# Cross-attention and a block-quantised FFN on eight cores: weight sums, filler matmuls and two engine queues reordered, down-projection magnitudes made in PSUM

## The chip, the cores and the metric

One Trainium2 chip, all 8 of its cores. Each core works alone on its own 512 of the 4096 tokens; there is no exchange between cores. The time is the device time of one launch in microseconds (us), that of the slowest core. Each core has five engines with queues of their own: TensorE (PE in the profile; PEld its weight loads), VectorE (DVE), ScalarE (ACT), GpSimd (POOL) and SyncE (SP), which here only issues DMAs. An engine runs its instructions in the order in which they are written, and waits on semaphores.

## The reference

For 4 x 1024 tokens of width 256 and a context of 77 keys per batch entry:

```
x = x + attention(layernorm(x), ctx)        # 16 heads of 16, softmax over 77 keys, biases on q, k, v, o
x = x + ffn(layernorm(x))

ffn:  h = gelu(q(x) @ q(w_fc).T + b_fc)     # 256 -> 1024, exact gelu
      y = q(h) @ q(w_proj).T + b_proj       # 1024 -> 256
q(v): blocks of 32 along the last axis; e = floor(log2(max|v|)) of the block;
      scale = 2**(e - 3);  round(v / scale) * scale
```

Everything is float32 in the reference. After q() the FFN's operands fit into bf16.

## The kernel before

A core has 4 tiles of 128 tokens, named by t = 0 to 3; the attention works on two halves of two tiles each. All instructions are written out by hand: for each engine a list of calls, one after the other, at the end of the engine's block, and each call waits on the semaphores of what it needs. The order of these lists is the order of the work.

The front: x, the context and the attention weights are loaded. VectorE makes LayerNorm's mean and variance per tile (`ln1_stats`, `ln1_moments`, `ln1_add_eps`), GpSimd the inverse root (`root1`), VectorE the normalised tile; TensorE transposes it (`x_transpose`, L474) and projects queries (`q_project`, L486); `keys` (L466) projects the context, and VectorE's `key_pairs` (L1113) and `rest_keys` put the keys into block-diagonal form. `max_scores` (L494) is a bf16 pass that only serves to find each row's maximum, which VectorE's `maxima` (L992) reduces; `max_transpose` (L520) turns the maxima. The exact scores (L537, L551) and ScalarE's exponentials follow, then `main_values`, `main_sums` and the rest parts, `spread_reciprocals` (L603) and VectorE's `reciprocal_sums` (L998) and `normalise` (L1005), and the output projection (`wo_project`, L628).

Meanwhile the FFN weights are quantised. For `w_fc` (n = 0) and `w_proj` (n = 1), in halves f, VectorE takes block maxima (`weight_block_max`, L962), scales them (`weight_scale`, L1065) and cuts them to a power of two (`weight_magnitudes`, L966, through the helper `exponent`). Adding such a magnitude and subtracting it again rounds a weight: GpSimd adds it into a bf16 copy (`round_weights`, L384); VectorE, or for two quarters GpSimd, subtracts it (`lower_weights`, L259), VectorE out of a copy of the magnitudes in PSUM (`place_magnitudes`, L1079). SyncE then has the DMA transpose the rounded weights (wfT, wpT; L284 to L288). Between its roundings GpSimd also adds the attention's output bias to the residual (`bias_x`, L357), and early on it splits the biases into three bf16 parts (`bias_parts`, L362 to L368), which SyncE moves to one row each (`b_rows`) before it loads `w_proj`.

The FFN, per tile t: LayerNorm again (`ln2_...`, `root2`), x rounded by the same add and subtract (GpSimd for t = 0, 1 in `round_x`, VectorE for t = 2, 3, L1046 and L1050), transposed on TensorE (`xq_transpose`, L642), copied by ScalarE (`xq_copy`, L841), `ffn1(t, f)` for the two halves of the hidden layer (L655 adds the bias row, L657 are two weight matmuls), ScalarE's `gelu` (L848), VectorE's block maxima and magnitudes of the hidden tile, rounding by an add (`round_hid`, L237, split between GpSimd and VectorE), transposes (`hq_transpose`, L694), ScalarE's `hq_copy` (L870), and `ffn2` (L702 to L706) into the result. As the hidden tile still holds the added magnitudes there, `ffn2` takes them off again by a small extra matmul (L703) with the column sums of the weights, which `weight_sums` (L668) makes once from wpT with eight matmuls. VectorE adds the residual (`residual2`, y, L1127) and SyncE stores each tile.

`fill` (L459) issues n matmuls of 240 columns on an unused buffer; their results are never read.

## Time and profile before

| | us |
|---|---|
| time, median of 2 runs (67.15 to 67.23) | 67.19 |
| the profiled execution's own time | 67.15 |
| its span, slowest core (core 2); other cores 64.9 to 65.5 | 65.6 |
| last y begins on VectorE, core 2 | 62.93 |

| engine | busy us | share of the span | instructions |
|---|---|---|---|
| TensorE matmul | 53.8 | 82% | 440 |
| VectorE | 45.7 | 70% | 118 |
| GpSimd | 35.1 | 54% | 76 |
| ScalarE | 29.0 | 44% | 64 |

The mean granted TensorE clock of the eight cores is 0.969 to 0.974, and 0.998 on core 5. All rows are of core 2 unless core 5 is named. In a timeline a row is a run of like instructions: start, time until the last one's end, engine, line, operation, output<-inputs, their shapes, xcount, and in brackets the engine's idle time ahead of it with what ended it. Ends of matmuls are modelled, so that a row can reach past the start of the next one.

### The profile page before, as it was taken

What the parts mean: (1) busy time and instruction counts of PE and PEld (TensorE: products, weight loads), DVE (VectorE), ACT (ScalarE), POOL (GpSimd) and SP (SyncE); (2) the same over time, 40 slices, a digit from 0 to 9 for tenths busy, and PEclk for the clock granted to TensorE, in tenths of its full rate; (3) what the DMA queues carried; (4) which work ended last, traced back from release to release, by engine and by line L of the source; (5) the groups of instructions that cost most, each with busy time, mean ns of one, the idle gap of its engine ahead of it and who ended that gap; (6) DMA issues with size and microseconds to landing.
All of it is one profiled execution on the core that took longest, in us unless ns stands there. A gap on an engine that the chain in (4) does not pass through costs nothing.

```text
span 65.6 us, 1592 instructions; the slowest of 8 cores (64.9 to 65.6 us)
## 1 busy us (share of the span) xinstructions
PE 53.8 (82%) x440; PEld 35.3 (54%) x441; DVE 45.7 (70%) x118; ACT 29.0 (44%) x64; POOL 35.1 (54%) x76
## 2 busy tenths in 40 slices
PE   0899994977995999999959998599761998899930
PEld 0333983645674754876847755464241354787810
DVE  2004619689949976999886899757789995996220
ACT  3400004450725593107900597223903549969700
POOL 4914998890000009999999974913500857753000
PEclk9999999999999999999999999999998559999999
DMA  0586999601970000000044008099400000002222
GB/s 0 88 137 177 389 407 252 235 9 40 300 305 10 0 0 0 0 10 5 0 81 79 0 0 160 0 165 84 87 0 0 0 0 0 0 0 80 90 80 80
DMA packets 6632, 5.49 MB, mean 84 GB/s; under 512 B 4692, under 2 KB 5600, under 8 KB 6496
## 3 DMA queue, kind: packets, MB, share of 16 engines
q1 hardware_dynamic: 6312, 5.25, 32.1%
q10 hardware_dynamic: 312, 0.14, 1.4%
q8 instruction: 4, 0.07, 0.4%
q14 instruction: 4, 0.03, 0.2%
HBM read 3.81 MB, written 0.52 MB: 66 GB/s over the span
## 4 chain that ended last, share of the span: by engine, by line
PE 26%; POOL 23%; issue 20%; DVE 11%; ACT 8%; DMA 6%; DVEq 1%; POOLq 0%; ACTq 0%
DMA consts<-const 6%; PE ps L706 5%; POOL wf_q L384 5%; POOL rstd L303 4%; POOL wp_q L384 3%; POOL x_in L357 3%; PE ps L486 3%; PE ps L657 3%; PE ps L694 2%; PE ps L537 2%; ACT prob L829 2%; ACT hqT L870 2%; PE ps L628 2%; PE ps L719 2%; PE ps L655 2%
## 5 line engine op out<-in xcount | busy, mean ns | idle before, releaser
L237 POOL TENSOR_TENSOR hq<-hid,h_mag 128x512 bf16<-128x512 f32 (+1 forms) x7 | 6.1, 894 | 6.1 <-DVE h_mag L966 6.1
L357 POOL TENSOR_TENSOR x_in<-x_in,out_row 128x256 f32<-128x256 f32 x4 | 2.9, 736 | 10.0 <-ACT out_row L833 10.0
L992 DVE TENSOR_REDUCE neg_max<-ps 128x8 bf16<-128x616 f32 x8 | 6.2, 795 | 1.4 <-PE ps L494 1.3
L829 ACT ACTIVATE prob<-ps 128x512 f32<-128x512 f32 x10 | 5.4, 607 | 3.8 <-PE ps L537 3.2
L454 PE MATMUL ps<-idle 128*128 128x512 bf16 x12 | 4.8, 584 | 1.9 <-DVE idle L1136 1.9
L303 POOL TENSOR_TENSOR rstd<-mv,neg_half 128x1 f32<-128x1 f32 (+1 forms) x7 | 4.0, 572 | 4.0 <-DVE mv L1022 3.0
L657 PE MATMUL ps<-wfT,xqT 128*128 128x512 bf16 x16 | 5.7, 442 | 0.1
L962 DVE TENSOR_REDUCE h_mag<-hid 128x16 f32<-128x512 f32 x8 | 5.3, 680 | 0.6 <-ACT hid L848 0.6
L848 ACT ACTIVATE hid<-ps 128x512 f32<-128x512 f32 x8 | 4.7, 600 | 2.2 <-PE ps L657 2.2
L817 ACT ACTIVATE xnT<-ps 128x256 f32<-128x256 f32 x4 | 1.5, 384 | 8.7 <-PE ps L474 8.7
L486 PE MATMUL ps<-xnT,wqT 128*128 128x256 f32 x16 | 4.2, 395 | 1.1 <-ACT xnT L817 1.1
L870 ACT ACTIVATE hqT<-ps 128x512 bf16<-128x512 bf16 x8 | 4.7, 601 | 0.6 <-PE ps L694 0.5
L628 PE MATMUL ps<-woT,attnT 128*128 128x256 f32 x16 | 4.2, 397 | 0.8 <-DVE attnT L1005 0.7
L706 PE MATMUL ps<-wpT,hqT 128*128 128x256 bf16 x32 | 4.6, 272 | 0.2 <-ACT hqT L870 0.2
L972 DVE BATCH_NORM_STATS2 stats<-x_in 128x6 f32<-128x256 f32 x4 | 1.6, 420 | 4.4 <-DMA consts<-const 3.4
L384 POOL TENSOR_TENSOR wf_q<-wf_nat,w_mag 128x512 bf16<-128x512 f32 x4 | 4.1, 1055 | 0.0
L841 ACT ACTIVATE xqT<-ps 128x256 bf16<-128x256 bf16 x4 | 1.5, 383 | 5.8 <-PE ps L642 5.8
L384 POOL TENSOR_TENSOR wp_q<-wp_nat,w_mag 128x512 bf16<-128x512 f32 x4 | 4.1, 1054 | 0.0
L454 PEld LDWEIGHTS ps<-idle 128*128 128x128 bf16 x12 | 1.6, 137 | 4.6 <-issue 4.6
L655 PE MATMUL ps<-b_rows,ones 128*128 128x512 bf16 x7 | 3.1, 444 | 0.8 <-ACT xqT L841 0.8
L486 PEld LDWEIGHTS ps<-xnT,wqT 128*128 128x128 f32 x16 | 2.8, 189 | 1.8 <-issue 1.4
L852 ACT ACTIVATE xc<-x,mv 128x256 f32<-128x256 f32 x4 | 2.0, 506 | 3.9 <-DVE mv L1018 3.9
(130 smaller groups left out, 135.7 us busy)
## 6 DMA issues: line engine op xcount, KB each, us to landing
wf_nat<-w_fc SPq DMA_DIRECT2D x2, 512.0 KB, 7.3
wp_nat<-w_proj SPq DMA_DIRECT2D x1, 1024.0 KB, 6.2
out<-y SPq DMA_DIRECT2D x4, 128.0 KB, 1.9
x_in<-x SPq DMA_DIRECT2D x2, 128.0 KB, 4.6
wkT<-wk SPq DMA_DIRECT2D x1, 256.0 KB, 5.8
wqT<-wq SPq DMA_DIRECT2D x1, 256.0 KB, 6.1
x_in<-x SPq DMA_DIRECT2D x1, 256.0 KB, 6.5
wvT<-wv SPq DMA_DIRECT2D x1, 256.0 KB, 7.2
```

The costliest lines, as they stand in the source:

```text
L237: return engine.tensor_tensor(dst, src, h_mag[:, t, at:at + n].unsqueeze(2).unsqueeze(3).to_broadcast([P, n, HC, HSUB]), ALU.add)
L303: g.tensor_tensor(rstd[:, t:t + n], mv[:, t:t + n, 1], neg_half[:, 0:n], ALU.pow).then_inc(done, 1)
L384: g.tensor_tensor(dst, w, m, ALU.add).then_inc(s_wq, 1)
L454: mm(ps[:, PV0, :], idle[:, 0:P], idle[:, :], start=True, stop=True)
L486: i = mm(ps[:, Q0 + n, 0:HALF], wqT[:, k, n * P:(n + 1) * P], xnT[:, k, half(u)], start=(k == 0), stop=(k == KC - 1))
L628: i = mm(dst, attnT[:, n, tok(t)], woT[:, n, :], start=(n == 0), stop=(n == G - 1))
L657: i = mm(dst, xqT[:, t, k, :], wfT[:, f, k, :], start=False, stop=(k == KC - 1))
L706: i = mm(dst, hqT[:, t, m, :], wpT[:, m, :], start=False, stop=(m == MC - 1))
L829: a(prob[:, x, :, :].rearrange("p g n -> p (g n)"), ps[:, FILL_BANK[x], :], ACT.Exp, scale=DH ** -0.5).then_inc(s_exp, 1)
L870: a(hqT[:, t, f * MC // 2:(f + 1) * MC // 2, :].rearrange("p m n -> p (m n)"), ps_bf[:, HT0 + f, 0:512], ACT.Copy).then_inc(s_hTc, 1)
L962: return v.tensor_reduce(dst, src.rearrange("p (b k) -> p b k", k=BLK), AX.X, ALU.max, apply_absolute_value=True)
L992: v.tensor_reduce(neg_max[:, t, 2 * part:2 * part + 2, 0:2 * G].rearrange("p j (g i) -> p j g i", g=G), ps[:, MAX_BANK[s]:MAX_BANK[s] + 2, ...
```

## The change

Two things change. First, the magnitudes of `w_proj`: block maxima and scaled maxima of n = 1 are kept in a PSUM bank instead of SBUF, the exponent cut reads them there and writes SBUF for GpSimd, and `place_magnitudes(1, f)` becomes the same cut in place, where it had been a copy. `weight_block_max(1, f)` therefore also waits for the eight maxima reductions that use that bank. Second, the lists of calls: on GpSimd the fold copies come first, the bias parts later, and bias additions stand between weight roundings; on TensorE the first filler has 15 matmuls instead of 20, two fillers of 8 and 5 are new around `xq_transpose(2)`, `weight_sums` goes ahead of `ffn1(1,1)`, and some transposes and score passes move; ScalarE's and VectorE's lists are reordered to match. SyncE's list is as before.

Cut to its core (unchanged lines between the pieces left out):

```diff
             # GpSimd
+            folds()
             root1(0, 1)
             sum_selectors()
             root1(1, 1)
-            bias_parts()
             repeated_context()
             root1(2, 2)
+            bias_parts()
+            k_rest_blocks()
             selectors()
-            k_rest_blocks()
-            folds()
+            round_weights(0, 0)
             bias_x(0)
+            round_weights(0, 1)
             bias_x(1)
-            round_weights(0, 0)
+            round_weights(0, 2)
             bias_x(2)
-            round_weights(0, 1)
-            round_weights(0, 2)
             round_weights(0, 3)
...
+            bias_x(3)
             lower_weights(1, 2)
-            lower_weights(1, 3)
-            bias_x(3)
             root2(0)
             root_power(0)
+            lower_weights(1, 3)
             root2(1)
             # TensorE
-            fill(20, 6)
+            fill(15, 6)
             keys(0)
-            keys(1)
             x_transpose(0)
             x_transpose(1)
+            keys(1)
...
             q_project(1, 0)
+            q_project(1, 1)
             max_scores(1, 0)
-            q_project(1, 1)
+            max_scores(1, 1)
             values_inputs()
-            max_scores(1, 1)
...
+            max_scores(3, 1)
             main_values(0)
-            max_scores(3, 1)
             main_sums(0)
             max_transpose(1)
...
             ffn1(1, 0)
+            weight_sums()
             ffn1(1, 1)
-            weight_sums()
+            fill(8, 6)
             xq_transpose(2)
+            fill(5, 6)
             ffn1(2, 0)
             ffn1(2, 1)
+            hq_transpose(0, 0)
             xq_transpose(3)
             added_transpose(0)
-            hq_transpose(0, 0)
             ffn1(3, 0)
             ffn1(3, 1)
+            ffn2(0, 0)
             hq_transpose(0, 1)
-            ffn2(0, 0)
             # ScalarE
+            gelu_table()
             ln2_centre(0)
             ln2_centre(1)
-            gelu_table()
             ln2_divide(0)
+            ln2_divide(1)
             attended_copy(1)
-            ln2_divide(1)
             xq_copy(0)
+            ln2_centre(2)
             xq_copy(1)
             gelu(0, 0)
-            ln2_centre(2)
             gelu(0, 1)
             ln2_centre(3)
             gelu(1, 0)
+            gelu(1, 1)
             xq_copy(2)
-            gelu(1, 1)
             # VectorE
-            def exponent(m):
-                return v.tensor_scalar(m.bitcast(I32), m.bitcast(I32), EXPONENT, HALF_BIT, ALU.bitwise_and, ALU.bitwise_or)
+            def exponent(m, dst=None):
+                return v.tensor_scalar((m if dst is None else dst).bitcast(I32), m.bitcast(I32), EXPONENT, HALF_BIT, ALU.bitwise_and, ALU.bitwise_or)
...
+            raw_mag = (w_mag[0], mag_ps[1])
             def weight_block_max(n, f):
...
+                if n:
+                    dve.wait_ge(s_mx, 8)
-                done["w", n, f] = step(block_max(w_mag[n][:, blocks], (wf_nat, wp_nat)[n][:, cols]))
+                done["w", n, f] = step(block_max(raw_mag[n][:, blocks], (wf_nat, wp_nat)[n][:, cols]))
...
-                exponent(w_mag[n][:, weight_half(f)[0]]).then_inc(s_wmag, 1)
+                exponent(raw_mag[n][:, weight_half(f)[0]], w_mag[n][:, weight_half(f)[0]]).then_inc(s_wmag, 1)
...
-                done["pm", n, f] = step(v.tensor_copy(mag_ps[n][:, part], w_mag[n][:, part]))
+                done["pm", n, f] = step(exponent(mag_ps[1][:, part]) if n else v.tensor_copy(mag_ps[0][:, part], w_mag[0][:, part]))
...
-            key_pairs(kb_bf, KEYS, s_kbb, 1)
             ln1_moments(2)
             ln1_moments(3)
             ln1_add_eps(2, 2)
+            key_pairs(kb_bf, KEYS, s_kbb, 1)
...
+            maxima(3, 1)
             weight_block_max(1, 0)
-            maxima(3, 1)
             weight_scale(1, 0)
+            weight_magnitudes(1, 0)
             weight_block_max(1, 1)
-            weight_magnitudes(1, 0)
-            weight_scale(1, 1)
             reciprocal_sums(0)
             place_magnitudes(0, 0)
             lower_weights(0, 0)
+            weight_scale(1, 1)
+            place_magnitudes(0, 1)
             weight_magnitudes(1, 1)
             lower_weights(0, 1)
-            place_magnitudes(0, 1)
...
-            round_hid(0)
             hid_scale(1, 1)
             hid_magnitudes(1, 1)
+            round_hid(0)
```

Three places of the new order, as the engines see them. On TensorE from `ffn1(1,1)` (L655 with L657) to the first matmul of `ffn1(2,0)`; L668 is `weight_sums`, L642 `xq_transpose(2)`, L459 `fill`. Before:

```order
L655 MATMUL ps<-b_rows,ones 128x512
L657 MATMUL ps<-wfT,xqT 128x512 x2
L668 MATMUL ps<-wpT,fold 128x256 x8
L642 MATMUL ps<-consts,xq 128x128 x2
L655 MATMUL ps<-b_rows,ones 128x512
```

and now:

```order
L668 MATMUL ps<-wpT,fold 128x256 x8
L655 MATMUL ps<-b_rows,ones 128x512
L657 MATMUL ps<-wfT,xqT 128x512 x2
L459 MATMUL ps<-idle 128x240 x8
L642 MATMUL ps<-consts,xq 128x128 x2
L459 MATMUL ps<-idle 128x240 x5
L655 MATMUL ps<-b_rows,ones 128x512
```

The weight sums stand ahead of the last three matmuls of tile 1, and eight and five fills around the transposes.

On TensorE from `ffn1(2,1)` to `ffn1(3,0)`; the first L694 is `hq_transpose(0,0)`, L642 `xq_transpose(3)`, L680 the transposes of tile 0's extra columns. Before:

```order
L655 MATMUL ps<-b_rows,ones 128x512
L657 MATMUL ps<-wfT,xqT 128x512 x2
L642 MATMUL ps<-consts,xq 128x128 x2
L680 MATMUL ps<-consts,hq 128x128
L694 MATMUL ps<-consts,hq 128x128 x4
L655 MATMUL ps<-b_rows,ones 128x512
```

and now:

```order
L655 MATMUL ps<-b_rows,ones 128x512
L657 MATMUL ps<-wfT,xqT 128x512 x2
L694 MATMUL ps<-consts,hq 128x128 x4
L642 MATMUL ps<-consts,xq 128x128 x2
L680 MATMUL ps<-consts,hq 128x128
L655 MATMUL ps<-b_rows,ones 128x512
```

The transposes of the rounded hidden tile 0 now come ahead of those of x's tile 3.

On VectorE behind `round_x(3)` (L1050, and L1052 in the changed file): block maxima of tile 1, then the rounding of tile 0's part (L237), scale and magnitudes of tile 1. Before:

```order
L1050 TENSOR_TENSOR xq<-xn,x_mag 128x8x2x16
L962 TENSOR_REDUCE h_mag<-hid 128x16 x2
L237 TENSOR_TENSOR hq<-hid,h_mag 128x8x4x8
L1097 TENSOR_SCALAR h_mag<-h_mag 128x32
L966 TENSOR_SCALAR h_mag<-h_mag 128x32
L962 TENSOR_REDUCE h_mag<-hid 128x16 x2
```

and now:

```order
L1052 TENSOR_TENSOR xq<-xn,x_mag 128x8x2x16
L964 TENSOR_REDUCE h_mag<-hid 128x16 x2
L1103 TENSOR_SCALAR h_mag<-h_mag 128x32
L968 TENSOR_SCALAR h_mag<-h_mag 128x32
L237 TENSOR_TENSOR hq<-hid,h_mag 128x8x4x8
L964 TENSOR_REDUCE h_mag<-hid 128x16 x2
```

The rounding has moved behind tile 1's scale and magnitudes.

## Rows read from the trace of the kernel before

**Rows 1.** The page, part 2: granted TensorE clock in 40 slices.

```profile
PEclk9999999999999999999999999999998559999999
```

**Rows 2.** List of cores: span, mean granted clock.

```profile
core 2: 65.6 us, clock 0.974
...
core 5: 64.9 us, clock 0.998
```

**Rows 3.** Timeline, TensorE, core 2: start, duration, [idle ahead <- releaser].

```profile
46.31 0.38 PE L655 MATMUL ps<-b_rows,ones 128*128 128x512 bf16 x1
...
47.97 1.03 PE L668 MATMUL ps<-wpT,fold 128*128 128x256 bf16 x8 [0.85 <-DMA wpT<-wp_q]
49.91 0.27 PE L642 MATMUL ps<-consts,xq 128*128 128x128 bf16 x2 [0.91 <-DVE xq L1050]
50.81 0.58 PE L655 MATMUL ps<-b_rows,ones 128*128 128x512 bf16 x1 [0.63 <-ACT xqT L841]
51.19 1.06 PE L657 MATMUL ps<-wfT,xqT 128*128 128x512 bf16 x2
```

**Rows 4.** Timeline, TensorE, core 5.

```profile
50.37 0.38 PE L655 MATMUL ps<-b_rows,ones 128*128 128x512 bf16 x1 [0.62 <-ACT xqT L841]
50.59 0.59 PE L657 MATMUL ps<-wfT,xqT 128*128 128x512 bf16 x2
...
52.18 0.38 PE L694 MATMUL ps<-consts,hq 128*128 128x128 bf16 x4 [0.19 <-POOL hq L237]
```

**Rows 5.** Windows, core 2: stretch, its length, TensorE busy (instructions), granted clock.

```profile
50.81:53.32 2.51, 2.51 (x7) 0.50 0.00 0
```

**Rows 6.** Windows, core 5.

```profile
50.37:51.66 1.29, 1.29 (x6) 1.00 0.00 0
```

**Rows 7.** Timeline, VectorE, core 2, its last instruction.

```profile
62.93 0.42 DVE L1127 TENSOR_TENSOR y<-ps,x 128x256 f32<-128x256 f32 x1 [0.67 <-PE ps L706]
```

**Rows 8.** Timeline, VectorE, core 5, its last instruction.

```profile
62.03 0.42 DVE L1127 TENSOR_TENSOR y<-ps,x 128x256 f32<-128x256 f32 x1 [0.67 <-PE ps L706]
```

**Rows 9.** Timeline, GpSimd, core 2.

```profile
40.19 0.61 POOL L396 TENSOR_TENSOR xn<-xn,x_mag 128x256 f32<-128x256 f32 x1 [1.00 <-DVE x_mag L966]
...
53.74 1.62 POOL L237 TENSOR_TENSOR hq<-hid,h_mag 128x512 bf16<-128x512 f32 x2 [0.80 <-DVE h_mag L966]
```

**Rows 10.** Timeline, TensorE, core 2, ahead of 32 us.

```profile
6.54 2.21 PE L459 MATMUL ps<-idle 128*128 128x240 bf16 x20
...
27.22 0.27 PE L520 MATMUL ps<-consts,neg_max 128*128 128x128 bf16 x2
...
31.76 1.06 PE L603 MATMUL ps<-rsum,spread 128*128 128x128 f32 x8
```

**Rows 11.** Timeline, VectorE, core 2.

```profile
11.13 0.36 DVE L1113 SCALAR_TENSOR_TENSOR kb_bf<-ps,consts 128x154 bf16<-128x154 f32 x1
...
26.28 0.80 DVE L992 TENSOR_REDUCE neg_max<-ps 128x8 bf16<-128x616 f32 x1 [0.58 <-PE ps L494]
27.00 0.17 DVE L1065 TENSOR_SCALAR w_mag<-w_mag 128x32 f32<-128x32 f32 x1
...
28.75 1.08 DVE L1065 TENSOR_SCALAR w_mag<-w_mag 128x32 f32<-128x32 f32 x1
...
46.73 0.42 DVE L962 TENSOR_REDUCE x_mag<-xc 128x8 f32<-128x256 f32 x1 [0.38 <-issue]
...
52.56 0.65 DVE L237 TENSOR_TENSOR hq<-hid,h_mag 128x256 bf16<-128x256 f32 x1
```

**Rows 12.** Timeline, SyncE's DMA queue, core 2.

```profile
13.88 0.51 SPq L277 DMA_DIRECT2D wp_nat<-w_proj  x1
```

**Rows 13.** DMA issues: KB each, median us to landing.

```profile
wp_nat<-w_proj SPq DMA_DIRECT2D x1, 1024.0 KB, 6.2
...
wfT<-wf_q SPq DMA_TRANSPOSE x2, 3.2
wpT<-wp_q SPq DMA_TRANSPOSE x2, 4.9
```

More of the change, by code:

```diff
@@ L888, in _ @@
             x_copy(3)
+            q_copy(q_bf, s_qb, 1, 0)
             q_copy(q, s_qc, 1, 0)
-            q_copy(q_bf, s_qb, 1, 0)
+            q_copy(q_bf, s_qb, 1, 1)
             q_copy(q, s_qc, 1, 1)
-            q_copy(q_bf, s_qb, 1, 1)
             max_copy(0)
@@ L935, in _ @@
             hq_copy(1, 0)
+            hq_copy(1, 1)
             mag_spread(2)
-            hq_copy(1, 1)
             hq_copy(2, 0)
@@ L1054, in weight_half @@
                 return slice(f * blocks, (f + 1) * blocks), slice(f * blocks * BLK, (f + 1) * blocks * BLK)
+            mag_ps = [ps[:, MAG_BANK, D + n * 2 * HB:D + (n + 1) * 2 * HB] for n in range(2)]
+            raw_mag = (w_mag[0], mag_ps[1])
             def weight_block_max(n, f):
@@ L1059, in weight_block_max @@
                 dve.wait_ge(ld["wp" if n else f"wf{f}"], 16)
-                done["w", n, f] = step(block_max(w_mag[n][:, blocks], (wf_nat, wp_nat)[n][:, cols]))
+                if n:
+                    dve.wait_ge(s_mx, 8)
+                done["w", n, f] = step(block_max(raw_mag[n][:, blocks], (wf_nat, wp_nat)[n][:, cols]))
             def weight_scale(n, f):
                 dve.wait_ge(s_dve, done["w", n, f])
-                m = w_mag[n][:, weight_half(f)[0]]
+                m = raw_mag[n][:, weight_half(f)[0]]
                 done["ws", n, f] = step(v.tensor_scalar(m, m, TINY, POW_BF16, ALU.max, ALU.mult))
@@ L1069, in weight_magnitudes @@
                 dve.wait_ge(s_dve, done["ws", n, f])
-                exponent(w_mag[n][:, weight_half(f)[0]]).then_inc(s_wmag, 1)
-            mag_ps = [ps[:, MAG_BANK, D + n * 2 * HB:D + (n + 1) * 2 * HB] for n in range(2)]
+                exponent(raw_mag[n][:, weight_half(f)[0]], w_mag[n][:, weight_half(f)[0]]).then_inc(s_wmag, 1)
             def place_magnitudes(n, f):
@@ L1167, in _ @@
             rest_values()
+            maxima(2, 0)
             weight_magnitudes(0, 0)
-            maxima(2, 0)
             weight_block_max(0, 1)
```

## The prediction

> **What bounds the kernel now.** I read the clock first. The page's PEclk row [rows 1] is at full speed but for two slices at 0.8 and 0.5 near the end, and the list of cores [rows 2] shows one core, core 5, with a mean granted clock of 0.998 and the shortest span, 64.9 us, against 0.974 and 65.6 on core 2, the slowest. So TensorE falls to its lower level (1.2 GHz instead of 2.4) once on core 2 and not on core 5. Then I read TensorE's timeline of core 2 around that place [rows 3]: ffn1(1,1) starts at 46.31; then it waits 0.85 us for the transposed projection weights (wpT), runs the eight weight sums from 47.97, waits 0.91 for VectorE's xq, transposes it at 49.91, waits 0.63 for ScalarE's copy, and starts ffn1(2,0) at 50.81. The two weight matmuls of ffn1(2,0) then take 1.06 us; core 5 has 0.59 for the same two [rows 4]. The six matmuls of ffn1(2,0) and ffn1(2,1) take 2.51 us at a granted clock of 0.50 on core 2 [rows 5], 1.29 at 1.00 on core 5 [rows 6]. The fall thus comes behind three waits in a row. From the start of ffn1(2,0) to that of the last y it is 62.93 - 50.81 = 12.12 us on core 2 and 62.03 - 50.37 = 11.66 on core 5 [rows 3, 4, 7, 8]. The difference, 0.46, is what an undisturbed clock is worth at the end: less than the 1.22 that the lower level costs locally, since other engines set part of what follows.
>
> Ahead of that stretch the end is set by a long alternation of TensorE and VectorE, and what an edit saves in GpSimd's queue is not saved at the end: GpSimd stands idle for 1.00 us for x_mag at 40.19 [rows 9].
>
> **The change part by part.** The sum is made against the profiled execution, 67.15 us, which is 0.04 below the median of 67.19.
>
> *Front.* Fifteen fills instead of 20: 20 fills last 2.21 us from 6.54 [rows 10]. A modelled end lies some 0.16 behind the next start (core 5: 50.37 + 0.38 against 50.59 [rows 4]), so a fill is 2.05 / 20 = 0.103; the keys come 0.5 earlier, but the transposes of xn behind them wait for normalised tiles: nothing. The copy kb_bf(1), 0.36 us on VectorE at 11.13 [rows 11], goes behind the moments and the variance that GpSimd's root of tiles 2 and 3 waits for. The gain is at least 0 and at most 0.36, as GpSimd's own queue stands ahead of the root too; I take half, 0.18. Maxima(3,1), 0.80 us from 26.28 [rows 11], end at 27.08, and the transposes that need them start at 27.22 [rows 10]. Their scores move ahead of main_values, some 1 us earlier. TensorE shows no idle time there and its ends are modelled, so between 0 and 0.25; I take 0.2. Together the middle of the kernel comes 0.38 earlier.
>
> *bias_parts later on GpSimd.* It falls behind two copies and the root of tiles 2 and 3, and b_rows and then wp_nat go out from SyncE behind it, about 3 us later (an estimate: behind the root, which ends near 12.8 us, its four waits in a row take the 1.8 us that they took before). wp_nat was issued at 13.88 and landed 6.2 later [rows 12, 13], at 20.1; now about 23. Its first reader, the block maxima, now stands behind maxima(3,1), at about 26. Cover 3 us: 0. If the cover were gone, each us late would be a us on VectorE.
>
> *Magnitudes in PSUM.* VectorE's weight_scale takes 0.17 us at 27.00, and the same operation 1.08 at 28.75, while GpSimd rounds weights [rows 11]. In PSUM I expect the short time: 0.9 us of VectorE freed. But the next thing on the path, spread_reciprocals at 31.76 [rows 10], starts when TensorE gets to it, not when VectorE is done. So 0; the bounds are 0 and -0.9. The Trainium skill, "SBUF — State Buffer", section "Who interferes with whom", says that copies and tensor_scalar in VectorE's two-port modes and GpSimd block each other for a whole instruction; the long row agrees, and a sum that let it count in full would be 0.9 shorter. Against the change, "VectorE: DVE Perf Modes" of the Trainium skill (the section on the TRN2 errata) gives a PSUM source 120 fixed cycles where SBUF has 58: as an estimate some 0.06 us more for each of the few small operations, off the path too.
>
> *Bias additions between weight rounding.* The first rounding moves into idle time ahead of the first bias addition, so the later ones leave GpSimd about 1 us earlier. GpSimd then waits longer at 40.19 [rows 9]. Value 0, bounds 0 and -0.4.
>
> *weight_sums ahead of ffn1(1,1), then eight fills.* wpT lands 4.9 us (median) after issue, where wfT takes 3.2 [rows 13]. Its issue follows the front's gain, so the weight sums start at 47.97 - 0.38 = 47.59. They last 1.03 [rows 3], and TensorE is free 0.16 before that end: 0.87 later, at 48.46. ffn1(1,1) is three matmuls at 0.215 (core 5: 50.37 to 50.59 [rows 4]): 49.11. Eight fills at 0.103: 49.93. So xq_transpose(2) is ready at 49.93 where it was 49.91: this queue eats the front's gain. VectorE's xq would be there at 49.53, and it is not last any more. The five fills behind it take 0.52 and fit into the 0.90 between transposes and ffn1(2,0). So ffn1(2,0) starts at 50.83: +0.02.
>
> *The clock.* From 47.59 to 50.83 TensorE now has 3.0 us of work without a break except 0.2 us, instead of two waits of 0.91 and 0.63. I expect the upper level to hold: -0.46, core 5's difference. Bounds 0 and -1.22, the local loss [rows 5, 6].
>
> *Tail.* round_hid(0) on VectorE (0.65 at 52.56 [rows 11]) goes behind the magnitudes of tile 1, for which GpSimd waits 0.80 at 53.74 [rows 9]. Upper bound 0.65; below, 0, or a loss from tile 0's second half of 0.4 coming later. ffn2(0,0) moves up into TensorE's waits. Tile 3's last steps don't move, so I take 0.4.
>
> Sum: 67.15 + 0.02 - 0.46 - 0.4 = **66.3 us**. Moves not named (table load, copies of q, LayerNorm centring) lie on ScalarE, which has waits in front of each: 0.
>
> **Rivals.**
> (B) The clock still falls. TensorE's wait for wpT stays, and it is longer now, as ffn1(1,1), which started at 46.31 [rows 3], no longer stands in front: 46.31 - 0.38 to 47.59 is 1.66 us of idle time instead of 0.85. For: seven of eight cores fell behind such a wait. Against: the work behind it is now dense; core 5 waited 0.62 ahead of ffn1(2,0) too [rows 4] and did not fall. Time: 67.15 + 0.02 and between 0 and -0.4 of the tail, 66.8 to 67.2, say 67.0. The Trainium skill, "TensorE: Matmul & The Clock Gate", section "HAM oscillation — how this bites in real kernels", has this: waits for a DMA between bursts of matmuls bring the clock down; by that rule B would hold, and only core 5 speaks against it.
> (C) Slower: hq_transpose(0,0) now stands ahead of xq_transpose(3). It needs GpSimd's rounded hidden tile: on core 5 it waited 0.19 for it, until 52.18, and lasts 0.38 [rows 4]. If GpSimd is no earlier, xq_transpose(3) goes from 51.66, where core 5's six matmuls end [rows 6], to about 52.56, 0.9 later, and tile 3 with it: 67.15 - 0.46 + 0.9 = 67.6. It decides from about 0.4 us of idle on TensorE for hq. Against: VectorE reaches tile 0's magnitudes 0.4 earlier, which pulls hq forward as much. Bounds 67.3 and 68.2, if the clock also falls.
> (D) Faster: wpT lands as wfT does, 3.2 instead of 4.9 after issue [rows 13]. Then TensorE's queue no longer sets xq_transpose(2), and VectorE does: 49.53, or 49.15 if its unexplained 0.38 at 46.73 [rows 11] goes too. 66.3 - 0.4 to - 0.7 is 65.6 to 65.9; with the PSUM relief reaching the end, 65.4.
>
> **How the numbers follow.** Forecast (A, clock holds, queue eats the front) 0.55, by itself 65.85 to 66.9; B 0.2; C 0.12; D 0.13. The point is A's 66.3. The range 65.6 to 67.5 leaves out about 0.06 of D, 0.02 of A, and 0.09 of C and B's tail: 0.17. Two per cent, 1.34 us, is about what a measurement tells from no change. Below 65.85 lie most of D and a little of A: 0.16; above 68.53 only the end of C with further bad luck: 0.03; the rest, 0.81, is within.
>
> **What would show it.** PEclk at full speed in every slice from 40 us on, and ffn1(2,0)'s two matmuls near 0.59, confirm the clock; a clock of 0.5 there is B. ffn1(1,1) and the fills standing between weight sums and xq_transpose(2) with no wait for xq before that transpose confirm that the queue eats the front; a start before 49.6 is D, and then wpT's landing tells why. Weight_scale(1,1) at about 0.2 confirms the PSUM part; an end that moves with it would make my zero wrong. Idle of TensorE for hq ahead of hq_transpose(0,0) is C. I am wrong altogether if the stretch from 33 to 46 us changes length, which I left as it was.

## The result, and the profile after

The changed kernel takes 66.46 us (median of 11 runs, 66.02 to 67.79), the kernel before 67.17 in the same call (10 runs). The ratio is 0.9874, 95% interval 0.9829 to 0.992: about 0.85 us faster (0.54 to 1.15), in the forecast range and near its point. In what follows a core falls when its granted clock drops to 0.50 for some microseconds. The medians include launches in which a core falls early, at 11 to 16 us in the profiles that show it, and is then about 1 us or more longer; the ratio leaves most of them out, and the stretches below are read from cores without such a fall.

The profiled execution of the changed kernel is such a launch: 67.23 us, span 65.7. First the list of cores (span, mean granted clock):

```profile
core 1: 64.2 us, clock 1.000
core 2: 65.7 us, clock 0.974
core 3: 64.9 us, clock 0.992
```

Core 2 fell; cores 1, 4, 5, 6 and 7 show 1.000, and what cores 0 and 3 lack (0.998, 0.992) lies behind their last matmuls. The page's clock row, of core 2:

```profile
PEclk9999999559999999999999999999999999999999
```

The dip that [rows 1] showed at 50 us is gone, and another stands near 13. No core of this execution has a granted clock of 0.50 between 40 and 60 us, where seven of eight had it before. The undisturbed core 3, TensorE's timeline (columns as in [rows 3]):

```profile
40.93 0.27 PE L642 MATMUL ps<-consts,xq 128*128 128x128 bf16 x2 [0.82 <-POOL xq L398]
...
46.66 1.03 PE L668 MATMUL ps<-wpT,fold 128*128 128x256 bf16 x8 [1.08 <-DMA wpT<-wp_q]
47.53 0.38 PE L655 MATMUL ps<-b_rows,ones 128*128 128x512 bf16 x1
...
48.18 0.98 PE L459 MATMUL ps<-idle 128*128 128x240 bf16 x8
49.00 0.27 PE L642 MATMUL ps<-consts,xq 128*128 128x128 bf16 x2
...
50.12 0.59 PE L657 MATMUL ps<-wfT,xqT 128*128 128x512 bf16 x2
...
51.74 0.38 PE L694 MATMUL ps<-consts,hq 128*128 128x128 bf16 x4 [0.39 <-POOL hq L237]
51.98 0.27 PE L642 MATMUL ps<-consts,xq 128*128 128x128 bf16 x2
...
52.87 0.38 PE L655 MATMUL ps<-b_rows,ones 128*128 128x512 bf16 x1 [0.45 <-ACT xqT L843]
```

The eight weight sums still wait 1.08 us for wpT, then ffn1(1,1), eight fills and the transposes follow without a break; ffn1(2,0)'s two matmuls take 0.59, not 1.06 [rows 3]. New is the wait of 0.39 for GpSimd's hq ahead of hq_transpose(0,0), with xq_transpose(3) (51.98) behind it; the wait for ScalarE's copy ahead of ffn1(3,0) is 0.45, where core 2 before had 0.21.

VectorE of core 3, the projection's magnitudes and the last y:

```profile
26.90 0.20 DVE L1073 TENSOR_SCALAR ps<-ps 128x32 f32<-128x32 f32 x1
27.20 0.19 DVE L968 TENSOR_SCALAR w_mag<-ps 128x32 int32<-128x32 int32 x1
...
30.27 0.19 DVE L1073 TENSOR_SCALAR ps<-ps 128x32 f32<-128x32 f32 x1
...
61.81 0.42 DVE L1133 TENSOR_TENSOR y<-ps,x 128x256 f32<-128x256 f32 x1 [0.67 <-PE ps L706]
```

The small operations on PSUM take 0.19 to 0.20 us each, where one took 1.08 before [rows 11].

With the starts of the same matmuls in both traces the kernel falls into stretches. Before, each stretch has one length on all cores but the first and the last; the changed kernel's are equal on all cores without a fall, but for the first, which is 3.13 on five cores and longer on two others:

| start to start | before | changed | forecast | measured |
|---|---|---|---|---|
| x_transpose(1) to x_transpose(2) | 3.32 | 3.13 | -0.18 | -0.19 |
| x_transpose(2) to exact scores | 7.23 | 6.87 | 0 | -0.36 |
| exact scores to main_sums(0) | 5.39 | 5.27 | -0.2, with the next | -0.12 |
| main_sums(0) to max_transpose(1) | 1.13 | 0.99 | | -0.14 |
| max_transpose(1) to wo_project(0) | 6.26 | 6.24 | 0 | -0.02 |
| wo_project(0) to xq_transpose(0) | 8.33 | 8.34 | 0 | +0.01 |
| xq_transpose(0) to last y (core 2 before) | 21.11 | 20.88 | -0.46 | -0.23 |
| sum | | | -0.84 | -1.05 |

The last row's forecast is 0.40 (queue) - 0.46 (clock) - 0.4 (tail). All eight cores of the changed kernel take 20.88 there; before, seven took 21.01 to 21.12, and core 5, without a fall, 20.66. In the first row two cores before, 5 and 6, already take 3.13: there x_transpose(1) itself comes without a wait for xn. The sum of -1.05 lies within the interval of the ratio.

### The profile page after: what moved, and what is told of

It reads as the page before. It is cut to its first block, busy times and chain, and to the rows that moved or that the text cites. A ratio compares the mean times of both kernels' runs of the same rounds, so it can differ in the third digit from the quotient of the medians.

```text
span 65.7 us, 1609 instructions; the slowest of 8 cores (63.8 to 65.7 us)
## 1 busy us (share of the span) xinstructions
PE 53.5 (81%) x447; PEld 36.5 (56%) x449; DVE 45.1 (69%) x118; ACT 29.2 (44%) x64; POOL 35.2 (54%) x76
## 4 chain that ended last, share of the span: by engine, by line
PE 48%; issue 13%; DVE 13%; DMA 9%; POOL 8%; ACT 3%; DVEq 1%; SPq 1%; POOLq 0%; ACTq 0%
DMA x_in<-x 9%; PE ps L486 8%; PE ps L706 6%; PE ps L537 4%; POOL rstd L303 3%; PE ps L628 3%; PE ps L694 3%; PE ps L551 3%; DVE x L1012 2%; PE ps L494 2%; DVE stats L1016 2%; POOL hq L237 2%; PE ps L595 2%; PE ps L719 2%; PE ps L569 2%
## 5 line engine op out<-in xcount | busy, mean ns | idle before, releaser
L237 POOL TENSOR_TENSOR hq<-hid,h_mag 128x512 bf16<-128x512 f32 (+1 forms) x7 | 6.2, 902 | 5.1 <-DVE h_mag L968 5.1
L486 PE MATMUL ps<-xnT,wqT 128*128 128x256 f32 x16 | 5.5, 503 | 0.5 <-ACT xnT L819 0.5
L454 PE MATMUL ps<-idle 128*128 128x512 bf16 x12 | 4.1, 508 | 1.9 <-DVE idle L1142 1.9
L657 PE MATMUL ps<-wfT,xqT 128*128 128x512 bf16 x15 | 4.5, 379 | 0.1
L486 PEld LDWEIGHTS ps<-xnT,wqT 128*128 128x128 f32 x16 | 3.7, 243 | 1.5 <-issue 0.8
L1133 DVE TENSOR_TENSOR y<-ps,x 128x256 f32<-128x256 f32 x4 | 1.7, 424 | 2.9 <-PE ps L706 2.9
L628 PEld LDWEIGHTS ps<-woT,attnT 128*128 128x128 f32 x16 | 2.7, 189 | 1.6 <-issue 1.3
```

The costliest lines, as they stand in the source:

```text
L237: return engine.tensor_tensor(dst, src, h_mag[:, t, at:at + n].unsqueeze(2).unsqueeze(3).to_broadcast([P, n, HC, HSUB]), ALU.add)
L454: mm(ps[:, PV0, :], idle[:, 0:P], idle[:, :], start=True, stop=True)
L486: i = mm(ps[:, Q0 + n, 0:HALF], wqT[:, k, n * P:(n + 1) * P], xnT[:, k, half(u)], start=(k == 0), stop=(k == KC - 1))
L628: i = mm(dst, attnT[:, n, tok(t)], woT[:, n, :], start=(n == 0), stop=(n == G - 1))
```

## The experiments

**1. The first filler back at 20.** Does the shorter filler cause the early fall?

```diff
-            fill(15, 6)
+            fill(20, 6)
```

> The changed kernel with its first filler back at 20 matmuls (15 in the change), nothing else. Theory: in the profiled execution of the changed kernel one core's granted clock is 0.50 for 3.4 us from 11.37, behind an idle TensorE from about 7.3 to 8.5 and again ahead of 10.09, and that core ends at 65.7 us while the others end at 63.8 to 64.9; launches with such a core (0.974) read 67.0 to 67.8 us, launches without one 66.0 to 66.5. Five fills more cost nothing, as the transposes of xn wait for tiles anyway, and close 0.5 us of that idle time. So no launch, or far fewer, should show a core at 0.974, and the median should be 66.1 to 66.2. Rival 1: the fall has another cause (the keys of head group 1 moved behind the transposes, a late load): a core at 0.974 shows as often as before and the median stays at 66.4 to 67.0. Rival 2: the fills delay the keys, and the time grows by up to 0.5 in every launch, 66.6.

Median 68.0 us (6 runs, before 67.77 in this call), ratio 0.9887 [0.9829, 0.9945]; 6 of 48 core executions fell, in 4 of 6 launches; of the changed kernel 7 of 104, in 6 of 13. So the shorter filler is not the cause: the theory failed. On cores without a fall x_transpose(2) to the exact scores takes 7.05 instead of 6.87. This 0.18 is no gain of the cut over the kernel before. ScalarE and TensorE of core 4:

```profile
19.43 0.38 ACT L827 ACTIVATE maxT<-ps 128x256 bf16<-128x256 bf16 x1 [1.45 <-PE ps L520]
```

```profile
20.45 0.71 PE L537 MATMUL ps<-q,kb 32*128 32x256 f32 x8 [0.65 <-ACT maxT L827]
```

The exact scores start 0.63 or 0.64 behind the end of maxT on all eight cores of this run, and 0.46 behind it both in the kernel before, with its 20 fills, and in the changed one. What TensorE waits for there is not shown. Another gap moves too: on six cores wo_project(2) starts 0.39 behind xq_transpose(0) instead of 0.23, and the last stretch takes 21.04 or 21.05.

**2. Without the two new fillers.**

```diff
-            fill(8, 6)
             xq_transpose(2)
-            fill(5, 6)
```

> The changed kernel without the two new fillers of 8 and 5 matmuls around xq_transpose(2); weight_sums stays ahead of ffn1(1,1). Theory: the fills are what keeps the clock up there, so the clock falls to 0.50 near 50 us on most cores, as in the kernel before, and the stretch from ffn1(2,0) to the last y grows from 11.7 to 11.96 by 0.3 to 0.5: 66.5 to 66.6 in a launch without a fall at the front. Rival: the dense order alone (weight_sums and ffn1(1,1) back to back) keeps the clock, then the time is the changed kernel's or up to 0.2 less on cores where the fills hold xq_transpose(2) back.

Ratio 0.9854 [0.978, 0.9929]. No core fell late in the profile; xq_transpose(0) to last y is 20.87 to 20.89 on all eight. The rival holds: the fills are not what keeps the clock. They cost nothing at the end either, though xq_transpose(2) comes 8.02 or 8.03 after xq_transpose(0) instead of 8.03 to 8.31: something else sets 20.88.

**3. The tail's order of before.**

```diff
-            hq_transpose(0, 0)
             xq_transpose(3)
             added_transpose(0)
+            hq_transpose(0, 0)
             ffn1(3, 0)
             ffn1(3, 1)
-            ffn2(0, 0)
             hq_transpose(0, 1)
+            ffn2(0, 0)
...
+            round_hid(0)
             hid_scale(1, 1)
             hid_magnitudes(1, 1)
-            round_hid(0)
```

> The changed kernel with the tail's order of before: hq_transpose(0,0) behind xq_transpose(3), ffn2(0,0) behind hq_transpose(0,1), VectorE's round_hid(0) ahead of tile 1's scale and magnitudes. The prediction gave the tail's reorder 0.4 us; then this kernel is 0.4 slower, 66.5 in an undisturbed launch. Rival: in the changed kernel TensorE waits 0.2 to 0.44 for GpSimd's hq ahead of hq_transpose(0,0), with xq_transpose(3) queued behind it, and from ffn1(2,0) to the last y it takes 11.66 to 11.96 us, no less than core 5's 11.66 before; then the reorder gains nothing and this kernel is equal, 66.1, or up to 0.3 faster.

Ratio 0.9904 [0.985, 0.9959]. On the six cores that kept their clock the stretch to the last y is 20.65 to 20.67: the old tail is 0.22 faster, so the reorder as a whole loses. Two cores fell at 48.35 and 48.16 and took 22.23 and 22.36; their wpT was late (weight sums 6.76 and 6.69 behind xq_transpose(0), waits of 2.11 and 2.04), but another core with 6.67 and a wait of 2.02 did not fall. In all launches 16 of 80 core executions fell; where, only the profiled one shows.

**4. The old place of q_project(1,1).**

```diff
-            q_project(1, 1)
             max_scores(1, 0)
-            max_scores(1, 1)
+            q_project(1, 1)
             values_inputs()
+            max_scores(1, 1)
```

> The changed kernel with q_project(1,1) again behind max_scores(1,0), and max_scores(1,1) behind the wait for the value inputs. From the start of q_project(1,0) to that of the exact scores it takes 5.62 us in the kernel before and 5.19 in the changed one. Theory: these two moves are the cause, and 0.42 of it comes from TensorE itself, which starts the value projection 2.57 us after q_project(1,0) in the kernel before and 2.15 in the changed one for the same matmuls; then this kernel is 0.42 slower at the exact scores and 0.3 to 0.42 slower at the end. Rival: the 0.42 comes from the score passes' waits that other edits removed (keys and copies that come earlier): then nothing changes.

x_transpose(2) to the exact scores is 7.30 on all eight cores, 0.43 more than in the changed kernel and 0.07 more than before; the ratio to before is 0.9974 [0.9915, 1.0033]. The theory holds. TensorE's timeline shows where; before (core 2):

```profile
15.09 1.10 PE L486 MATMUL ps<-xnT,wqT 128*128 128x256 f32 x4 [0.43 <-ACT xnT L817]
16.12 0.31 PE L494 MATMUL ps<-kb_bf,q_bf 32*128 32x154 bf16 x4
16.36 1.13 PE L486 MATMUL ps<-xnT,wqT 128*128 128x256 f32 x4
17.43 0.31 PE L494 MATMUL ps<-kb_bf,q_bf 32*128 32x154 bf16 x4
17.66 1.13 PE L719 MATMUL ps<-wvT,ctx_main 128*128 128x256 f32 x4
```

and changed (core 3):

```profile
14.89 1.97 PE L486 MATMUL ps<-xnT,wqT 128*128 128x256 f32 x8 [0.41 <-ACT xnT L819]
16.79 0.32 PE L494 MATMUL ps<-kb_bf,q_bf 32*128 32x154 bf16 x8
17.04 1.13 PE L719 MATMUL ps<-wvT,ctx_main 128*128 128x256 f32 x4
```

The same 16 matmuls start to end within 17.66 - 15.09 = 2.57 us in alternation and 17.04 - 14.89 = 2.15 in blocks, without a wait in either. Eight score matmuls in one block hold TensorE for 17.04 - 16.79 = 0.25, four alone for 0.24 and 0.23: 0.22 of the gain. The other 0.20 lies in the float32 projections, 1.03 + 1.07 against 1.90; why these are shorter in a block is not shown.

**5. Old tail, fills in the waits.** Eight fills ahead of weight_sums, five behind ffn1(1,1), five between the transposes of tiles 0 and 1, three ahead of tile 2's, and experiment 3's edit.

```diff
             x_transpose(0)
+            fill(5, 6)
             x_transpose(1)
...
+            fill(3, 6)
             x_transpose(2)
...
+            fill(8, 6)
             weight_sums()
             ffn1(1, 1)
-            fill(8, 6)
+            fill(5, 6)
```

> The changed kernel with the tail's order of before (as in the third experiment), eight fills ahead of weight_sums where TensorE waits for wpT, five instead of eight behind ffn1(1,1), and eight more at the front where TensorE waits for tiles: five between the transposes of tiles 0 and 1, three ahead of tile 2's. Theory: from xq_transpose(0) to the last y every core of the changed kernel took 20.88 us, the old tail 20.66 on the six cores whose clock held, so 0.22 comes back: 65.9 in an undisturbed launch. The late fall of two cores of that kernel, at 48.2 and 48.35 behind the wait for wpT, should go, as that wait now holds fills; the falls at 11 to 15 us, which 6 per cent of the cores showed in the changed kernel, should get fewer. Median 65.9 to 66.2. Rival 1: falls come as often as in the old tail (19 of 80 cores): median 67 or more. Rival 2: the fills at the front or ahead of weight_sums delay the transposes by 0.1 to 0.4, and the gain is eaten: 66.1 to 66.4 undisturbed.

Median 66.3 us (before 67.64), ratio 0.9838 [0.9768, 0.9909]; no late fall in the profile, 20.65 or 20.66 on all eight cores. As the theory says, for the stretch; 1 of 48 core executions fell (of experiment 3's, 16 of 80 and not the 19 of the expectation).

**6. Three parts undone, each read in its own stretch.**

```diff
+            key_pairs(kb_bf, KEYS, s_kbb, 1)
             ln1_moments(2)
             ln1_moments(3)
             ln1_add_eps(2, 2)
-            key_pairs(kb_bf, KEYS, s_kbb, 1)
...
-            max_scores(3, 1)
             main_values(0)
+            max_scores(3, 1)
...
-            raw_mag = (w_mag[0], mag_ps[1])
+            raw_mag = (w_mag[0], w_mag[1])
...
+                done["pm", n, f] = step(v.tensor_copy(mag_ps[n][:, part], w_mag[n][:, part]))
```

> The changed kernel with three parts undone that lie in different stretches, read each in its own: kb_bf(1) ahead of the moments again, max_scores(3,1) behind main_values again, and the projection's magnitudes in SBUF again, copied to PSUM, with the changed order kept. Theory: the first gives 0.19 us back between x_transpose(1) and x_transpose(2) (3.13 in the changed kernel, 3.32 before), the second 0.13 between main_sums and max_transpose(1) (0.99 and 1.12), the third nothing from max_transpose(1) to wo_project(0) (6.24 and 6.27) although VectorE's weight_scale(1,1) or a magnitude cut takes 0.5 to 1.1 us again where GpSimd rounds. The end is 0.3 later. Rival for the third: VectorE's lost 1 to 1.5 us reach normalise(0), and wo_project(0) comes 0.2 to 1 us later.

kb_bf(1): 3.28 instead of 3.13 at the least, 0.15. max_scores(3,1): main_sums to max_transpose 1.13 instead of 0.99, and the stretch ahead of it 5.39 instead of 5.27: both 0.26 together. The magnitudes: max_transpose(1) to wo_project(0) 7.01 to 7.03 on all cores instead of 6.24. The rival holds for the third part, at 0.78. VectorE of core 0:

```profile
25.92 0.80 DVE L994 TENSOR_REDUCE neg_max<-ps 128x8 bf16<-128x616 f32 x1 [1.71 <-PE ps L494]
26.83 1.22 DVE L964 TENSOR_REDUCE w_mag<-wp_nat 128x32 f32<-128x1024 f32 x1
...
28.59 0.90 DVE L968 TENSOR_SCALAR w_mag<-w_mag 128x32 int32<-128x32 int32 x1
...
30.54 0.94 DVE L1000 RECIPROCAL rsum<-ps 128x128 f32<-128x128 f32 x1
...
33.34 0.41 DVE L1007 TENSOR_TENSOR attnT<-attended,ps 128x256 f32<-128x256 f32 x1
```

and TensorE:

```profile
31.62 1.13 PE L603 MATMUL ps<-rsum,spread 128*128 128x128 f32 x8
33.90 1.38 PE L628 MATMUL ps<-woT,attnT 128*128 128x256 f32 x5 [1.14 <-DVE attnT L1007]
```

The magnitude cut takes 0.90 while GpSimd rounds (28.41 to 29.46), and VectorE then has no idle time before normalise(0) (33.34), for which wo_project waits 1.14. The kernel before, also with SBUF, has room for such stalls because its first block maxima stand ahead of maxima(3,1), which waits for TensorE; core 2 before:

```profile
24.48 1.22 DVE L962 TENSOR_REDUCE w_mag<-wp_nat 128x32 f32<-128x1024 f32 x1
```

From the end of maxima(3,1) to the reciprocals it takes 27.08 to 29.76 = 2.68 there, 25.45 to 28.52 = 3.07 in the changed kernel and 26.72 to 30.54 = 3.82 here. It is the magnitudes' PSUM bank that makes the block maxima wait for maxima(3,1), and this run keeps that order; no run moves them back alone.

**7. weight_sums behind ffn1(1,1) again, no fills.**

```diff
-            weight_sums()
             ffn1(1, 1)
-            fill(8, 6)
+            weight_sums()
             xq_transpose(2)
-            fill(5, 6)
```

> The changed kernel with weight_sums behind ffn1(1,1) again, and without the fillers of 8 and 5: TensorE's order of before from ffn1(1,0) to ffn1(2,1). Theory: weight_sums ahead of ffn1(1,1) is what keeps the clock (without the fills alone no core fell late), so most cores fall again near 50 us, about 4 of 8 in each launch as in the kernel before (a mean granted clock of 0.974 or less), and those take 0.3 to 0.5 us longer from xq_transpose(0) to the last y: 66.5 to 66.9. Rival: the front's earlier end changed when the wait for wpT falls, and the clock holds with either order: 66.1 without a fall on most cores.

Five of eight cores fell late (at 49.64 to 51.07), and 20 of 32 core executions show a fall; the median, 68.68 us against 67.64 before, holds early falls too (three cores of the profile). Core 1's TensorE,

```profile
48.78 0.27 PE L642 MATMUL ps<-consts,xq 128*128 128x128 bf16 x2 [1.38 <-DVE xq L1050]
49.67 0.59 PE L655 MATMUL ps<-b_rows,ones 128*128 128x512 bf16 x1 [0.62 <-ACT xqT L841]
50.06 1.06 PE L657 MATMUL ps<-wfT,xqT 128*128 128x512 bf16 x2
```

shows the waits of [rows 3] again and 1.06 for the two matmuls. Four cores with the late fall take 21.71 to 21.93 to the last y, and one, which is down until 57.9, 23.27; cores without it take 20.88. Experiment 2 differs in the order alone, so the order is the cause, as the theory says. The price, 0.8 to 1.05, is twice the 0.46 of before; why is not shown.

**8. hq_transpose(0,0) alone moved back.**

```diff
-            hq_transpose(0, 0)
             xq_transpose(3)
             added_transpose(0)
+            hq_transpose(0, 0)
```

> The changed kernel with hq_transpose(0,0) behind xq_transpose(3) and the added columns again, nothing else of the tail. Theory: this one move is what costs the new tail 0.22 us, as TensorE waits 0.2 to 0.44 there for GpSimd's hq with xq_transpose(3) queued behind: 20.66 instead of 20.88 us from xq_transpose(0) to the last y, or less if ffn2(0,0)'s and round_hid(0)'s moves gain; 65.9 in an undisturbed launch. Rival 1: it is VectorE's round_hid(0) behind tile 1's magnitudes that costs, and the stretch stays at 20.88. Rival 2: the clock falls late, as on two cores of the old tail.

20.38 on two cores, up to 20.86 on those with late weight sums, no late fall in the profile; 4 of 32 core executions fell; ratio 0.9837 [0.9718, 0.9956]. So the move costs 0.50, more than thought, and the tail's other two moves gain 0.27 (20.65 to 20.38). Where wpT is late, the queue now shows; core 1:

```profile
47.05 1.03 PE L668 MATMUL ps<-wpT,fold 128*128 128x256 bf16 x8 [1.84 <-DMA wpT<-wp_q]
...
48.57 0.98 PE L459 MATMUL ps<-idle 128*128 128x240 bf16 x8
49.39 0.27 PE L642 MATMUL ps<-consts,xq 128*128 128x128 bf16 x2
```

49.39 - 47.05 = 2.34, the forecast's 0.87 + 0.65 + 0.82.

**9. Experiment 8 with the eight fills ahead of weight_sums.**

```diff
+            fill(8, 6)
             weight_sums()
             ffn1(1, 1)
-            fill(8, 6)
             xq_transpose(2)
             fill(5, 6)
             ffn1(2, 0)
             ffn1(2, 1)
-            hq_transpose(0, 0)
             xq_transpose(3)
             added_transpose(0)
+            hq_transpose(0, 0)
```

> The changed kernel with hq_transpose(0,0) behind xq_transpose(3) again and its eight fills ahead of weight_sums instead of behind ffn1(1,1). In the kernel with the first of these alone, the stretch from xq_transpose(0) to the last y was 20.38 us on two cores and up to 20.86 where wpT came late: there xq_transpose(2) starts 2.34 us behind weight_sums, which is 0.87 + 0.65 + 0.82, the third term being the eight fills. Theory: ahead of weight_sums the fills stand in a wait and cost nothing, so xq_transpose(2) follows VectorE on every core, 8.04 us behind xq_transpose(0), and the stretch is 20.4 on all eight cores, without a late fall of the clock: 65.6 to 65.8 us in a launch without any fall, faster than the changed kernel's 66.1. Rival 1: without the fills behind ffn1(1,1) the clock falls late again on a core or two per launch (a fall cost 1.0 us in the new tail): 66.5 to 67. Rival 2: the stretch stays near 20.65, as in the kernel with the old tail.

20.38 to 20.44 on all eight cores, no late fall in the profile; median 66.22 against 68.18 before in this call, ratio 0.9818 [0.9751, 0.9885]. Core 3:

```profile
45.15 0.98 PE L459 MATMUL ps<-idle 128*128 128x240 bf16 x8
47.11 1.03 PE L668 MATMUL ps<-wpT,fold 128*128 128x256 bf16 x8 [0.97 <-DMA wpT<-wp_q]
...
48.67 0.27 PE L642 MATMUL ps<-consts,xq 128*128 128x128 bf16 x2
...
51.19 0.28 PE L642 MATMUL ps<-consts,xq 128*128 128x128 bf16 x2
...
51.47 0.38 PE L694 MATMUL ps<-consts,hq 128*128 128x128 bf16 x4
```

The fills lie in the wait, the transposes follow ffn1(1,1), and hq_transpose(0,0) at 51.47 no longer waits. Of the kernels run, this order is the best by its stretches, 0.5 ahead of the changed kernel; the ratios to before (0.9818 and 0.9874) do not separate the two. In all launches 6 of 48 core executions fell, four of them in one; where is not recorded, so rival 1 is excluded for the profiled launch alone.

**10. The same with eight fills at the front.**

```diff
             x_transpose(0)
+            fill(5, 6)
             x_transpose(1)
...
+            fill(3, 6)
             x_transpose(2)
```

> The kernel before in this call with eight more fills at the front: five between the transposes of tiles 0 and 1 and three ahead of tile 2's. Theory: early falls of the clock (11 to 18 us) come where TensorE waits for late tiles; of 48 core executions with these fills 1 fell, of 48 with 20 fills ahead of the keys 6, of 104 of the changed kernel 7. So fewer launches should show a core at 0.974 than in the kernel without them (about 4 in 10 launches there), and the median should be lower by 0.2 to 0.5, at the same time in undisturbed launches (0 to 0.1 more for fills that delay a transpose). Rival: the early falls come from late loads, which no fill of this size covers: as many launches show one, and the median is equal or 0.1 higher.

Median 67.23 (12 runs), ratio 0.9792 [0.974, 0.9845]; a core fell in 7 of 12 launches, 8 of 96 core executions (without these fills, in experiment 9, 3 of 6 and 6 of 48). The rival holds. Core 2 of the profile fell at 15.97:

```profile
13.77 0.84 PE L474 MATMUL ps<-ident,xn 128*128 128x128 f32 x4 [1.31 <-DVE xn L963]
...
15.45 3.25 PE L486 MATMUL ps<-xnT,wqT 128*128 128x256 f32 x8 [0.41 <-ACT xnT L821]
```

It had waited 1.31 us for tile 2's xn in spite of the fills. What decides which core falls early is not settled.

**11. The kernel before with weight_sums ahead of ffn1(1,1), nothing else.**

```diff
-            ffn1(1, 1)
             weight_sums()
+            ffn1(1, 1)
```

> The kernel before with one move: weight_sums ahead of ffn1(1,1), no fills and nothing else. Theory: this move alone keeps the clock near 50 us; the prediction priced that at 0.46 us, from core 5 of the profiled execution of before. Then most cores show a granted clock of 0.99 or more, the stretch from xq_transpose(0) to the last y is 20.65 instead of 21.0 to 21.1, and the time 66.7. Rival 1: without the earlier front the wait for wpT falls otherwise and cores still fall: 4 of 8 per launch, 67.2. Rival 2: ffn1(1,1) behind the weight sums delays xq_transpose(2) and gives the gain back: 67.0 to 67.2 with the clock held.

No core fell late; 20.62 to 20.64 to the last y on all eight, where before had 21.01 to 21.12 with the fall. In all launches 10 of 80 core executions show a fall, early or late, and 89 of 176 of the kernel before in the same call. Ratio 0.9921 [0.9866, 0.9975]. The theory holds: one move, worth 0.38 to 0.48. Core 1:

```profile
47.32 1.03 PE L668 MATMUL ps<-wpT,fold 128*128 128x256 bf16 x8 [1.10 <-DMA wpT<-wp_q]
48.19 0.38 PE L655 MATMUL ps<-b_rows,ones 128*128 128x512 bf16 x1
...
49.58 0.27 PE L642 MATMUL ps<-consts,xq 128*128 128x128 bf16 x2 [0.57 <-DVE xq L1050]
50.48 0.38 PE L655 MATMUL ps<-b_rows,ones 128*128 128x512 bf16 x1 [0.62 <-ACT xqT L841]
50.69 0.59 PE L657 MATMUL ps<-wfT,xqT 128*128 128x512 bf16 x2
```

The waits of 0.57 and 0.62 ahead of ffn1(2,0) are still there, and its two matmuls take 0.59. The waits for wpT are 1.02 to 1.98 on the eight cores, longer than the 0.57 to 1.01 of the kernel before.

**12. The kernel before with the magnitudes in PSUM**, and maxima(3,1) ahead of the first block maxima of w_proj.

```diff
+            raw_mag = (w_mag[0], mag_ps[1])
...
+            maxima(3, 1)
             weight_block_max(1, 0)
-            maxima(3, 1)
```

> The kernel before with the projection's magnitudes in PSUM, and maxima(3,1) ahead of the first block maxima of w_proj as that needs, nothing else. With the magnitudes back in SBUF the changed kernel lost 0.78 us from max_transpose(1) to wo_project(0) (7.02 instead of 6.24), while the kernel before, with SBUF and its own order, takes 6.27 there. Theory: in the order of before the stalls lay beside other work, so PSUM alone gains nothing: 6.2 to 6.3 again, and the same end; VectorE's weight_scale(1,1) falls from 1.08 to about 0.2. Rival: PSUM frees VectorE on the path there too, and wo_project(0) comes 0.3 to 0.8 earlier.

6.26 or 6.27 from max_transpose(1) to wo_project(0), as before; weight_scale(1,1) takes 0.20. 67.16 us in one run. Three cores fell late. The theory holds: alone, PSUM gains nothing.

## Why the prediction was right or wrong

The time came out as forecast, the sum's terms did not all; that they nearly cancel is luck.

*Front.* kb_bf(1) (0.18 forecast, 0.19 between the traces, 0.15 undone) and max_scores(3,1) (0.2 forecast, 0.26 measured) are right; the first holds where x_transpose(1) waits for xn, on six of eight cores before. **Missed:** the moves of q_project(1,1) and max_scores(1,1), which the forecast did not price at all: 0.43 of TensorE's own time (experiment 4). The stretch shows 0.36 of it (7.23 to 6.87), as from x_transpose(2) to the first score pass it now takes 0.83 instead of 0.75. With that the stretch is accounted for, and the cut from 20 fills to 15 is worth nothing there, as forecast: the 0.18 of experiment 1 is a gap that the kernel before does not have. bias_parts later costs nothing, as forecast: w_proj's load goes out at 16.93 instead of 13.88, and its block maxima (25.56) do not wait for it.

*PSUM.* "0, since TensorE sets spread_reciprocals" holds for the order of before (experiment 12), and between the two kernels the stretch stays too (6.26 and 6.24). What the forecast did not see is that the bank moves the first block maxima behind maxima(3,1), and that the cover of the old order goes with it: with that move and magnitudes in SBUF 0.78 are lost (experiment 6). PSUM is worth 0.78 only in an order that it needs itself. By the rule of the Trainium skill, "SBUF — State Buffer", section "Who interferes with whom", tensor_scalar in a two-port mode and GpSimd block each other for a whole instruction; 0.90 for the cut in SBUF beside GpSimd's rounding, and 0.19 for it out of PSUM, agree. The fixed cost that the Trainium skill, "VectorE: DVE Perf Modes", gives for PSUM sources in the section on the TRN2 errata shows as 0.20 against 0.17, less than the estimate of 0.06.

*Queue.* The forecast has xq_transpose(2) at 49.93, 8.49 behind xq_transpose(0) (41.82 - 0.38 = 41.44), where it stood at 8.09 before. It came 8.03 to 8.31 behind, because the weight sums started 5.60 to 5.98 behind xq_transpose(0) instead of 6.15. That is the luck of this launch: in experiment 4, which leaves this part as it is, they start 5.65 to 6.83 behind it, and xq_transpose(2) 8.03 to 9.17. Where wpT is early VectorE sets xq_transpose(2), as rival D has it, though wpT landed 4.3 to 4.7 us after issue and not 3.2. The arithmetic itself held (experiment 8). But the end does not feel it: in experiment 4 the last y stays at 20.88 or 20.89 up to an xq_transpose(2) of 8.64, as hq_transpose(0,0) waits for GpSimd anyway, and takes 21.05 and 21.42 only at 8.80 and 9.17. At the forecast's 8.49 the term would have been 0, not 0.40.

*Clock.* -0.46 is right in sign and about in size (0.38 to 0.48 in experiment 11), and the order of TensorE's work is the cause (experiments 7 and 11). The forecast's reason failed: the fills are not needed (experiment 2), and the waits ahead of ffn1(2,0) need not go, since 0.57 and 0.62 are still there in experiment 11. What in the order of weight_sums and ffn1(1,1) keeps the clock stays open. Rival B's rule, the Trainium skill, "TensorE: Matmul & The Clock Gate", section "HAM oscillation — how this bites in real kernels", that waits for a DMA between bursts bring the clock down, does not decide it by itself here: in experiment 11 no core fell behind waits for wpT of up to 1.98 us, longer than those of the kernel before, and of the longest waits two were followed by a fall (2.04 and 2.11, experiment 3) and two were not (2.02, experiment 3, and 2.17, experiment 4).

*Tail.* The term that failed: -0.4 forecast, +0.25 measured (20.63 in experiment 11 to 20.88; 0.22 against experiment 3). ffn2(0,0) and round_hid(0) together gain 0.27, but hq_transpose(0,0) ahead of xq_transpose(3) costs 0.50. That is rival C's mechanism, at the place and with about the 0.4 of idle time that it named; I had it as a case by itself with 0.12, when it was a term of the sum. It also sets the 20.88: hq_transpose(0,0) stands 10.82 behind xq_transpose(0) on all eight cores, and xq_transpose(3) behind it at 11.05, where experiment 9 has 10.21 to 10.60.

The misses nearly cancel: -0.36 and -0.02 and -0.06 at the front, +0.65 in the tail, -0.40 in the queue. That is -0.19, about the difference of the two sums.

## What to carry to other kernels

Price a reorder by each engine's own time as well as by its waits: blocks of like matmuls ran 0.42 us shorter than the same ones alternating. When a consumer that waits for a slow engine is moved ahead of a producer that other work needs, its wait is a term of the sum, whatever else the edit gains. An edit can bring a move with it that uses up the cover it was judged by (here the first block maxima behind maxima(3,1)): price the two together, and undo the edit in the new order as well as testing it alone in the old one.

## What the runs showed of the hardware

TensorE's clock near 50 us hung on whether the three matmuls of ffn1(1,1) stood ahead of the wait for wpT or, behind the weight sums, after it. With weight_sums ahead of ffn1(1,1) 2 of 88 profiled cores fell there; with the order of before 15 of 24 did. The early fall I had not foreseen; in the changed kernel's core 2 it looks like this on TensorE:

```profile
8.46 0.64 PE L466 MATMUL ps<-ctxT,wkT 128*128 128x77 f32 x4 [0.99 <-DMA wkT<-wk]
...
10.09 0.41 PE L474 MATMUL ps<-ident,xn 128*128 128x128 f32 x2 [0.77 <-DVE xn L961]
...
11.12 3.51 PE L486 MATMUL ps<-xnT,wqT 128*128 128x256 f32 x8 [0.22 <-ACT xnT L819]
```

and as a window (stretch, its length, TensorE busy, granted clock):

```profile
11.37:14.78 3.41, 3.41 (x10) 0.50 0.38 129
```

q_project(0) takes 3.51 us there, behind waits of 0.99 and 0.77, and 1.97 on core 3. Core 2 of experiment 7 waited 0.93 and 0.81 at the same two places and did not fall there: these waits alone do not tell which core falls. Such a fall came on 1 of 8 cores of this execution, and neither five fills more ahead of the keys nor eight between the transposes removed it.
